# Masked keys in a graph attention kernel: zeros in the values and in their column of ones instead of a bias row in the scores

### Which function is being tuned?

```python
h = relu(layernorm(x)); x = x + relu((adj @ h) @ kernel) * used_rows
h = relu(layernorm(x))
q, k, v = split(h @ W_qkv)                       # 8 heads of 64
dots = (q @ k.T) * 64 ** -0.5
m2 = mask[:, None, :, None] & mask[:, None, None, :]
dots = where(m2, dots, -big)
attn = softmax(dots) * 0.33
attn = attn + 0.33 * where(m2, adj, 0) + 0.33 * exp(-where(m2, adj, big))
x = x + (attn @ v) @ W_out + b_out
```

### What does the change do?

The bias row of the score products, its 32 transfers and the memset of the matching row of ones in `qb` are gone; minus the row maximum moves up one row. A masked key now gets zero values: the eviction of the values is scaled by a column that is 1/32 or 0 for each key. The column beside the values holds the mask of the keys instead of ones, and GpSimd copies it there for each element, with a new semaphore that TensorE waits for before the first `attend` of an element. The spare column `DH + 1` of the values, which no product reads, is no longer written.

```diff
@@ -73,7 +73,7 @@
 M_USES, M_FIRST = 7, 2
 
 O_USES = HEADS + 2
-MOVES = 13
+MOVES = 12
 
 
 def gnn_kernel(nc, x, adj, nodemask, k0, w_qkv, w_out, b_out, identity, bias_rows, out):
@@ -118,6 +118,7 @@
         slab = sb("slab", [P, 2, 2, PAIRS, N], F16)
         mask_all = sb("mask_all", [P, 2, N], F16)
         mask_cols = sb("mask_cols", [P, B, NT], F16)
+        value_scale = sb("value_scale", [P, B, NT], F32)
         mean_cols = sb("mean_cols", [P, B, NT], F16)
         node_count = sb("node_count", [P, B], F32)
         one_over = sb("one_over", [P, B], F32)
@@ -182,6 +183,7 @@
         mask_biased = sem("mask_biased")
         nodes_summed = sem("nodes_summed")
         mean_cols_ready = sem("mean_cols_ready")
+        used_placed = sem("used_placed")
         mask_turned = sem("mask_turned")
         columns_ready = sem("columns_ready")
         kernel_high = sem("kernel_high")
@@ -339,16 +341,6 @@
                 for half in range(2):
                     wait(sp, s_full[half], s_score(f - 1, 4 * g + 3, half) + 1 if f else 0)
 
-            def move_bias(f, g):
-
-                if f == 0:
-                    sp.wait_ge(bias_stored, 16)
-                    sp.wait_ge(ones_placed, 1)
-                    sp.wait_ge(ones_ready, 2)
-                scores_done(f, g)
-                row = bias_rows[f].unsqueeze(0).unsqueeze(0)
-                sp.dma_start(km[DH:DH + 1, 4 * g:4 * g + 4, :], row.to_broadcast([1, 4, N])).then_inc(moved[g], 16)
-
             def move_parts(g, parts):
                 for tile, rows, which, part in parts:
                     for odd in range(2):
@@ -373,7 +365,7 @@
 
                 sp.wait_ge(m_free, m_max(f, g) + 1)
                 scores_done(f, g)
-                row = qb[DH + 1:DH + 2, 4 * g:4 * g + 4, :].rearrange("o h (t n) -> o (h t) n", t=NT)
+                row = qb[DH:DH + 1, 4 * g:4 * g + 4, :].rearrange("o h (t n) -> o (h t) n", t=NT)
                 sp.dma_start(row, m_row[:, :]).then_inc(max_moved, 16)
 
             def store(b, p):
@@ -420,8 +412,6 @@
                 load_b()
                 store_mask_bias()
                 move_mask_bias(0, 0)
-                move_bias(0, 1)
-                move_bias(0, 0)
                 load_adj(1)
                 load_x(1)
                 move_high(0, 0)
@@ -438,12 +428,10 @@
                 move_maxima(b, p, 1)
                 if load:
                     load_adj(b + 2)
-                move_bias(b + 1, 0)
                 move_high(b + 1, 0)
                 if load:
                     load_x(b + 2)
                 move_low(b + 1, 0)
-                move_bias(b + 1, 1)
                 move_maxima(b + 1, 1 - p, 0)
                 if load:
                     move_mask_bias(b + 2, p)
@@ -586,20 +574,23 @@
                     g = h // 4
                     pe.wait_ge(moved[g], MOVES * 16 * (b + 1))
                     pe.wait_ge(max_moved, 16 * (2 * b + g + 1))
+                    if b == 0 and g == 0:
+                        pe.wait_ge(ones_placed, 1)
 
                 wait(pe, s_free[half], s_score(b, h, half))
                 for k in range(2):
                     cols = slice((2 * half + k) * P, (2 * half + k + 1) * P)
                     nc.tensor.matmul(s_ps[:, half, k, :], ka[:, h, cols], qa[:, h, :],
                                      start=True, stop=False)
-                    last = nc.tensor.matmul(s_ps[:, half, k, :], km[0:DH + 2, h, cols],
-                                            qb[0:DH + 2, h, :], start=False, stop=True)
+                    last = nc.tensor.matmul(s_ps[:, half, k, :], km[0:DH + 1, h, cols],
+                                            qb[0:DH + 1, h, :], start=False, stop=True)
                 last.then_inc(s_full[half], 1)
 
             def attend(b, p, h, half):
 
                 if half == 0:
                     if h == 0:
+                        pe.wait_ge(used_placed, b + 1)
                         both_evacuated(b, F_V + NT - 1)
                         pe.wait_ge(wc_split, 1)
                     wait(pe, o_free, O_USES * b + h)
@@ -922,7 +913,7 @@
                 act.wait_ge(f_full, F_USES * f + i + 1)
                 nc.scalar.activation(vh[:, p, jt, :, 0:DH],
                                      f_ps[:, i % 2, :].rearrange("p (h d) -> p h d", d=DH),
-                                     ACT.Copy, scale=1 / W_SCALE).then_inc(f_hi, 1)
+                                     ACT.Copy, scale=value_scale[:, f, jt:jt + 1]).then_inc(f_hi, 1)
 
             def mean_scaled(f):
 
@@ -1271,7 +1262,7 @@
                 i = F_V + jt
                 dve.wait_ge(f_hi, hi_count(f, i))
                 nc.vector.scalar_tensor_tensor(
-                    vl[:, p, jt], f_ps[:, i % 2, :].rearrange("p (h d) -> p h d", d=DH), 1 / W_SCALE,
+                    vl[:, p, jt], f_ps[:, i % 2, :].rearrange("p (h d) -> p h d", d=DH), value_scale[:, f, jt:jt + 1],
                     vh[:, p, jt, :, 0:DH], ALU.mult, ALU.subtract).then_inc(f_free[i % 2], 1)
 
             def lo_u(f, ft):
@@ -1329,10 +1320,8 @@
                                                x1[:, p, rows, :], ALU.mult, ALU.add).then_inc(o_free, 1)
 
             def constants():
-                nc.vector.memset(vh[:, :, :, :, DH:DH + 2], 1.0)
                 nc.vector.memset(minus_half[:], -0.5)
                 nc.vector.memset(ones[:], 1.0).then_inc(ones_ready, 1)
-                nc.vector.memset(qb[DH:DH + 1].bitcast(F32), TWO_ONES).then_inc(ones_ready, 1)
 
             def cast_mask():
                 dve.wait_ge(raw_loaded[0], 32)
@@ -1365,6 +1354,7 @@
                 m = m_ps[:, 0:B * NT].rearrange("p (b t) -> p b t", t=NT)
                 for kind, (a, c) in enumerate(((1.0, 0.0), (GONE, -GONE))):
                     nc.vector.tensor_scalar(par_all[:, :, kind, :], m, a, c, ALU.mult, ALU.add)
+                nc.vector.tensor_scalar(value_scale[:], m, 1 / W_SCALE, None, ALU.mult)
                 nc.vector.tensor_copy(mask_cols[:], m).then_inc(columns_ready, 1)
 
             def count_nodes():
@@ -1645,8 +1635,15 @@
                 nc.gpsimd.tensor_tensor(p_s[:, h % 2, half, LO, :], p_f[:, h % 2, half, :],
                                         p_s[:, h % 2, half, HI, :], ALU.subtract).then_inc(p_lo[half][h % 2], 1)
 
+            def place_used(f, p):
+
+                pool.wait_ge(f_full, F_USES * f + F_V + 1)
+                nc.gpsimd.tensor_copy(vh[:, p, :, :, DH:DH + 1],
+                                      mask_cols[:, f, :].unsqueeze(2).unsqueeze(3).to_broadcast([P, NT, HEADS, 1]),
+                                      ).then_inc(used_placed, 1)
+
             def place_ones():
-                nc.gpsimd.memset(km[DH:DH + 2].bitcast(F32), TWO_ONES).then_inc(ones_placed, 1)
+                nc.gpsimd.memset(km[DH:DH + 1].bitcast(F32), TWO_ONES).then_inc(ones_placed, 1)
                 pool.wait_ge(ones_placed, 1)
 
             def first():
@@ -1656,6 +1653,7 @@
                 norm_rstd(0, 1)
                 g_low(0, 0)
                 add_b(0, 0)
+                place_used(0, 0)
                 g_low(0, 1)
                 h_low(0, 1)
 
@@ -1678,6 +1676,7 @@
                 p_low(b, 7, 0)
                 g_low(f, 1)
                 add_b(f, q)
+                place_used(f, q)
 
             def final(b, p):
                 p_low(b, 0, 1)
```

### What does the profiler show before the change?

The page is one execution under the profiler, slowest core; times in us unless marked ns, Lnnn a source line. Parts: engine busy times, 40 slices in busy tenths (PEclk is TensorE's granted clock), DMA queues, the critical chain, the costliest instruction groups (busy, mean ns, idle before and its releaser), DMA issues.

```text
span 1186.0 us, 28989 instructions
## 1 busy us (share of the span) xinstructions
PE 1149.6 (97%) x11708; PEld 684.8 (58%) x11708; DVE 1026.7 (87%) x1734; ACT 860.1 (73%) x1303; POOL 543.2 (46%) x273
## 2 busy tenths in 40 slices
PE   3889999999999999999999999999999999999997
PEld 2446565656666556565556656556565656656566
DVE  5888888988889888898988889888898988889885
ACT  4479587686968769587685967769587685967753
POOL 1244627264281724627265282734627265272631
PEclk9899999999999999999999999999999999999999
DMA  3422506143060422506143070421505133060220
GB/s 140 117 55 62 123 2 154 31 103 82 3 165 19 112 73 56 129 2 149 36 102 83 1 167 19 112 73 51 134 2 147 37 95 90 2 165 20 54 72 20
DMA packets 85892, 90.70 MB, mean 76 GB/s; under 512 B 8576, under 2 KB 77312, under 8 KB 85760
## 3 DMA queue, kind: packets, MB, share of 16 engines
q1 hardware_dynamic: 85760, 88.86, 30.2%
HBM read 29.96 MB, written 8.40 MB: 32 GB/s over the span
## 4 chain that ended last, share of the span: by engine, by line
PE 68%; DVE 23%; issue 4%; ACT 3%; POOL 1%; DMA 1%; ACTq 0%; SPq 0%; DVEq 0%
PE f_ps L469 30%; PE o_ps L469 11%; DVE p_s L1295 9%; PE s_ps L571 5%; PE s_ps L593 4%; PE s_ps L595 4%; PE o_ps L614 4%; PE o_ps L618 4%; PE o_ps L616 3%; DVE p_s L1291 2%; ACT p_s L964 2%; PE m_ps L628 2%; DVE stats L1177 2%; DVE hT L1211 1%; POOL rstd L1618 1%
## 5 line engine op out<-in xcount | busy, mean ns | idle before, releaser
L1645 POOL TENSOR_TENSOR p_s<-p_f,p_s 128x1024 f16<-128x1024 f32 x126 | 274.6, 2196 | 453.2 <-DVE p_s L1291 240.4
L1285 DVE TENSOR_REDUCE maxima<-s_ps 128x2 f32<-128x1024 f32 x256 | 304.8, 1218 | 20.9 <-PE s_ps L571 20.9
L955 ACT ACTIVATE p_f<-s_ps 128x1024 f32<-128x1024 f32 x256 | 255.1, 1017 | 14.1 <-PE s_ps L595 14.1
L964 ACT ACTIVATE p_s<-p_f 128x1024 f16<-128x1024 f32 x204 | 208.2, 1050 | 7.9 <-PE o_ps L618 5.0
L614 PE MATMUL o_ps<-vh,p_s 128*128 128x65 f16 x2048 | 200.9, 194 | 0.6 <-DVE o_pair L1314 0.6
L618 PE MATMUL o_ps<-vh,p_s 128*128 128x65 f16 x2048 | 200.9, 193 | 0.0
L616 PE MATMUL o_ps<-vl,p_s 128*128 128x64 f16 x2048 | 200.7, 192 | 0.0
L614 PEld LDWEIGHTS o_ps<-vh,p_s 128*128 128x128 f16 x2048 | 186.7, 98 | 18.2 <-DVE o_pair L1314 1.3
L616 PEld LDWEIGHTS o_ps<-vl,p_s 128*128 128x128 f16 x2048 | 185.6, 98 | 16.8
L593 PE MATMUL s_ps<-qa,ka 128*128 128x512 f16 x512 | 194.3, 379 | 0.7 <-issue 0.6
L595 PE MATMUL s_ps<-qb,km 66*128 66x512 f16 x512 | 194.5, 380 | 0.0
(11 more groups left out here) (104 smaller groups left out, 1894.0 us busy)
## 6 DMA issues: line engine op xcount, KB each, us to landing
adj_sb<-in_adj SPq DMA_DIRECT2D x16, 1024.0 KB, 5.9
qa<-slab SPq DMA_DIRECT2D x128, 128.0 KB
ka<-slab SPq DMA_DIRECT2D x128, 128.0 KB
xin<-in_x SPq DMA_DIRECT2D x16, 512.0 KB, 6.9
km<-slab SPq DMA_DIRECT2D x64, 128.0 KB
qb<-slab SPq DMA_DIRECT2D x64, 128.0 KB
out<-x SPq DMA_DIRECT2D x15, 512.0 KB, 3.0
mask_all<-mask_bias_rows SPq DMA_DIRECT2D x16, 128.0 KB, 3.1
```

The source lines that it names most:

```text
L955: nc.scalar.activation(p_f[:, h % 2, half, :].rearrange("p (k n) -> p k n", k=2), s_ps[:, half], ACT.Exp, scale=DH ** -0.5).then_inc(s_fre ...
L964: nc.scalar.activation(p_s[:, h % 2, half, HI, :], p_f[:, h % 2, half, :], ACT.Copy).then_inc(p_hi[half][h % 2], 1)
L1285: nc.vector.reduce_max(maxima[:, h:h + 2, it], s_ps[:, j % 2], AX_X).then_inc(s_free[j % 2], 1)
L1645: nc.gpsimd.tensor_tensor(p_s[:, h % 2, half, LO, :], p_f[:, h % 2, half, :], p_s[:, h % 2, half, HI, :], ALU.subtract).then_inc(p_lo[half ...
```

### How long did it take before?

| what | value |
|---|---|
| time, median of 3 runs | 1188.62 us (1188.56 to 1188.97) |
| time of the profiled execution | 1187.82 us, span 1186.0 us |
| granted TensorE clock, mean of the span | 0.996 |
| busy, VectorE / ScalarE / GpSimd | 87% / 73% / 46% |
| chain that ended last, by engine | PE 68%, DVE 23%, issue 4%, ACT 3%, POOL 1%, DMA 1% |
| longest waits of TensorE | 9.2, 5.5 and 5.0 us, all in the first 35 us; then 2.2 us in 4 times; none of the list was ended by a DMA |
| hardware DMA queue | 30.2% of 16 engines' span, 88.86 MB |
| VectorE at the start | memset of a row of qb from 1.62 us for 1.76 us, first statistics of x at 4.79 us |

### What happened to the run time?

Change in run time: +0.33%.

| | before | after |
|---|---|---|
| time, median | 1188.59 us (1187.19 to 1189.11, 6 runs) | 1192.57 us (1190.33 to 1193.45, 6 runs) |
| ratio, 95% interval | | 1.0033 (1.0022 to 1.0043) |
| profiled execution: time, span | 1187.82, 1186.0 us | 1190.33, 1188.5 us |
| one element: (first to 27th rstd on GpSimd from 80 us on) / 13 | (1022.93 - 95.76) / 13 = 71.32 us | (1024.95 - 94.50) / 13 = 71.57 us |

The change costs 0.25 us in each of 15 periods, 3.8 us.

A forecast was written before the change was run, and what follows sets the result against it. TensorE, busy for 97% of the span, was taken to set the pace. Removals counted 0 us; 16 x (0.03 + 0.01), about 0.6 us slower, gave 1189.2 us, with a range of 1187.2 to 1192.0.

The forecast's parts named there:

- the slower evictions: Value evictions, 4 per element: about 0.06 us more on VectorE, 0.1 on ScalarE, mostly hidden behind TensorE; 0.03 us an element.
- ScalarE, rightly costed at nearly nothing: Value evictions on ScalarE: about 0.1 us more each with a column scale, mostly hidden, inside the 0.03 us an element.
- What was removed: Score product's 66th row, two bias transfers per element and the 1.76 us memset of a qb row: 0 us each.
- The copy on GpSimd: Copy of 32 elements per partition behind the bias addition: at most 1 us, fitting into 2.22 us idle before rstd.
- TensorE's new wait: One more semaphore wait on TensorE per element, long satisfied: 0.01 us.
- The strongest way to the other side: Value evictions free banks later, next products wait: 0.16 us four times an element, 10 us, 1199 us; slower had chance 0.16.

### Why was the prediction wrong?

It said 1189.2 us, within 0.2% of the kernel before, in a range that ended at 1192.0, and gave a chance of 0.16 to slower; the time was 1192.57 us against 1188.59, a ratio of 1.0033 (1.0022 to 1.0043).

**The main cause.** The low half of the values is evicted by VectorE, four times per batch element. With its scale read from a column in memory instead of a constant, one such eviction takes 741 ns instead of 679. VectorE works without a gap where these evictions stand, and TensorE's next products wait for the banks that it frees, so each period grows by the full 4 x 62 ns = 0.25 us: 71.57 us instead of 71.32, and 15 periods make 3.8 us of the 4.0 us measured. The rest is well within the interval, which reaches from 2.6 to 5.1 us. It was shown both ways: the kernel before with this one operand alone took 1192.27 us (ratio 1.0029, 1.0018 to 1.0040), and the changed kernel with this one operand made constant took 1189.41 us (1.0005, 0.9997 to 1.0013).

**The step that failed: the slower evictions were said to hide behind TensorE's work ("TensorE works meanwhile, so most hides; I give it 0.03 us an element").** It was 0.25 us. The sizes of the two longer evictions had been read well (62 ns on VectorE where 60 were expected, 87 ns on ScalarE where 100 were expected); the room for them had not been looked for. It was inferred from TensorE, busy 97% of the span, and from the chain of waits, which in this stretch named only TensorE. A chain names one path. In the trace of the kernel before, VectorE has no idle time either from 539.05 us to 553.03 us, and its low-half evictions have 0.1 us of idle time before them in all 64. The two paths were tied to within some 0.05 us, and the one through VectorE got longer. The trace of the kernel before had the sign of it among the waits of TensorE's weight loads, not of its matmuls: 15 times, for 7.0 us together, a load waited for VectorE's low half, 0.47 us each time, and in the element looked at it started 0.05 us after VectorE was done. In the kernel after it is 30 times and 14.8 us.

The Trainium skill, page "Perfetto Trace Analysis", section "Identifying the Most-Contended Engine", says that the busy share of matmuls is no good measure of how near TensorE is to its limit, because they are pipelined. The trace agrees: in the kernel before, the matmuls' records cover all of the 16 us from 539 to 555 us, and in the same stretch a weight load waited 0.47 us for VectorE.

**ScalarE, rightly costed at nearly nothing, though by the wrong argument.** Its evictions grew more than VectorE's, and the loss was the same without that: with a constant scale on ScalarE alone the changed kernel took 1192.24 us (1.0032, 1.0020 to 1.0044). The reason is not that TensorE works meanwhile. VectorE, which needs ScalarE's high half, was busy with older work and came to it late: about 0.2 us after its end at the tightest of the four evictions of one element, more than the 87 ns added. With the column on ScalarE alone, VectorE waited for it once in 64 evictions, for 0.2 us. The Trainium skill, page "ScalarE: Activation LUTs", section "What ACT_TABLE_LOAD costs", states that each column operand of an activation adds about 93 ns. The trace has 87 ns, and agrees.

**What was removed: rightly nothing.** A score product with 65 rows of the array takes 380 ns, as with 66; dropping the 32 bias transfers and the memset gained nothing that could be measured. The copy on GpSimd takes 0.33 us where at most 1 us was allowed, and GpSimd still idles 2.33 us two steps later, in front of the next step that waits for VectorE. No run shows the 0.01 us given to TensorE's new wait by itself. With both scales constant and all else of the change in place, the kernel took 1188.68 us against 1188.5 (1.0004, 0.9994 to 1.0013).

**The strongest way to the other side** was named: slower evictions that hold back the products behind them. But it charged both engines' extra time, 0.16 us four times an element, which gave 1199 us. Only VectorE's part reaches the end, as VectorE always came to ScalarE's high half after it was done. Priced with VectorE's 62 ns alone, the same sentence gives 1188.6 + 15 x 0.25 = 1192.3 us. It should have been the forecast. What told the two engines apart in the trace of the kernel before is who waited for them: TensorE's weight loads for VectorE's low half, 15 times, and nothing for ScalarE's high half.

### What carries over to other kernels?

Before an added cost is called hidden, ask the trace two things of that very instruction: whether its own engine was idle in front of it, and who waited for its end. VectorE had no idle time before its low halves, and TensorE's weight loads waited for them, so every nanosecond was paid. Nothing waited for ScalarE's high halves, so none was. Idle time in front of an instruction alone doesn't make its growth free, as its end moves too. Ask for the waits of the weight loads as well as those of the matmuls, whose overlapping records can cover a short wait. A chain of waits that shows one engine doesn't say that the others have slack; look for a second engine without gaps in the same stretch. And a per-partition scale in place of a constant is not free, 62 ns on VectorE and 87 ns on ScalarE here, so such a factor would better go to an instruction for which nothing waits, or into an operand that is prepared once; neither was tried here.

### What did the runs show beside this?

TensorE's granted clock falls to its lower level near the start: between 30 and 36 us its mean was 0.50 before and after the change. In five of the six profiled executions it falls a second time, for about 4 us between 65 and 75 us, and not always in the same place. In the kernel before this second fall came just behind a stretch in which TensorE had worked in pieces with waits for the maxima between them; windows (us, busy time of PE, PEld, DVE, ACT and POOL, granted clock, DMA share, GB/s):

```profile
66.00:70.00 4.00, 2.53 (x13) 0.78 (x11) 4.00 (x5) 2.89 (x6) 1.98 (x1) 1.00 0.87 199
70.00:72.00 2.00, 1.77 (x5) 0.54 (x6) 2.00 (x4) 1.14 (x3) 2.00 (x2) 0.56 0.08 17
72.00:74.00 2.00, 2.00 (x7) 0.79 (x6) 2.00 (x2) 1.23 (x5) 0.75 (x1) 0.59 0.00 0
```

The clock was at the lower of its two levels, 1.2 GHz, most of that time, and the product of 12 matmuls that fell into it took 4.17 us. In the profiled execution of the changed kernel the clock stayed at 1.00 there and the same product took 2.76 us; this product again in the two kernels' own rows, before first:

```profile
70.77 4.17 PE L469 MATMUL f_ps<-gT,h_s 128*128 128x512 f16 x12
```

```profile
70.91 2.76 PE L457 MATMUL f_ps<-gT,h_s 128*128 128x512 f16 x12
```

That is 1.4 us, which the changed kernel didn't pay in this one execution, and most likely the reason why the profiles understate its loss: the spans differ by 2.5 us where the medians differ by 4.0. The times of all executions point the same way: of 24 of the kernel before, the four with a mean granted clock of 0.997 took 1185.6 to 1186.7 us and the other 20, at 0.996, 1187.2 to 1190.2 us. The profiled executions of the four experiments all had such a product, of 4.12 to 4.45 us. The period of one element, taken behind this place, isn't touched by it and was the safer measure. What decides whether the clock falls this second time stays open.
